# Long cross attentions: load and GpSimd's preparation one stage earlier, small clears, query parts ahead of the keys' low parts

## What was changed

SyncE's loads of the context and GpSimd's part wait for the count s - 1 instead of s. GpSimd rounds the weights first and then writes the value tiles: only the elements that no later copy writes are cleared, instead of the whole tiles. VectorE handles all four query quads before the first low part of the keys.

```diff
             def sp(self, sp, s, ctxT):
-                sp.wait_ge(stage_done, s)
+                sp.wait_ge(stage_done, s - 1)
...
             def pool(self, pool, s):
-                pool.wait_ge(stage_done, s)
-                for v, heads in zip(self.v, self.heads):
-                    pool.memset(v, 0.0)
-                    pool.drain()
-                    for group in heads:
-                        pool.memset(group[:, :, :, HD], 1.0)
-                pool.drain().then_inc(self.v_ones, 1)
-                if self.shared:
-                    pool.tensor_copy(self.halves, const("fold")).then_inc(self.halves_ready, 1)
+                pool.wait_ge(stage_done, s - 1)
                 pool.wait_ge(wp_loaded[self.slot], 64 * self.loads)
                 kv = wp[self.slot][:, 1:2 if self.shared else 3, :, :].rearrange("p a k n -> p (a k) n")
                 pool.tensor_copy(self.w["hi"], kv)
                 pool.drain()
                 pool.tensor_tensor(self.w["lo"], kv, own(self.w["hi"]), ALU.subtract).then_inc(self.w_ready, 1)
+
+                for v, heads in zip(self.v, self.heads):
+                    pool.memset(v[:, KT * self.VW:], 0.0)
+                    if not self.shared:
+                        pool.memset(v[:, FULL * self.VW:FULL * self.VW + HD], 0.0)
+                    groups = v[:, 0:KT * self.VW].rearrange("p (t g w) -> p t g w", t=KT, g=K2)
+                    for g, group in enumerate(heads):
+                        pool.memset(group[:, :, :, HD], 1.0)
+                        if self.shared:
+                            pool.memset(groups[:, :, g, HG * self.VH:], 0.0)
+                pool.drain().then_inc(self.v_ones, 1)
+                if self.shared:
+                    pool.tensor_copy(self.halves, const("fold")).then_inc(self.halves_ready, 1)
                 self.pool_x(pool, 0)
...
                         .then_inc(self.q_ready, 1)
                     dve.drain()
-                    self.dve_k(dve, 0, 0, quad, 4 + quad)
+                for c in range(4):
+                    self.dve_k(dve, 0, 0, c, 4 + c)
```

## What the kernel has to compute

```python
def _L2_xattn_ref(q, k, v, Wq, Wo):          # k = v = ctx_1024, (8, 1601, 256)
    Q = _split(q @ Wq.T, N_HEADS)
    K = _split(k @ Wq.T, N_HEADS)
    V = _split(v @ Wq.T, N_HEADS)            # the same weights for all three
    scores = jnp.einsum('bhqd,bhkd->bhqk', Q, K) / jnp.sqrt(jnp.asarray(d_k, Q.dtype))
    attn = jax.nn.softmax(scores, axis=-1)
    out = jnp.einsum('bhqk,bhkd->bhqd', attn, V)
...
def _L3_xattn_ref(query, key, value, Wq, bq, Wk, bk, Wv, bv, Wo, bo):
    Q = _split_heads(query @ Wq.T + bq)
    K = _split_heads(key @ Wk.T + bk)
    V = _split_heads(value @ Wv.T + bv)
    scores = jnp.einsum('bhqd,bhkd->bhqk', Q, K) / jnp.sqrt(jnp.float32(HEAD_DIM))
    attn = jax.nn.softmax(scores, axis=-1)
    out = jnp.einsum('bhqk,bhkd->bhqd', attn, V)
...
x = x + _L2_xattn_ref(_layernorm(x, axis=-1), ctx_1024, ctx_1024, L2_xattn_Wq, L2_xattn_Wo)
```

## Where the time went without the edit

| what | value |
| --- | --- |
| time, median of 3 (lowest to highest) | 2784.82 us (2783.99 to 2789.31) |
| the profiled execution: time, span | 2784.89 us, 2783.1 us |
| TensorE (PE) busy | 2503.1 us, 90% |
| VectorE (DVE) busy | 1615.2 us, 58% |
| ScalarE (ACT) busy | 1172.8 us, 42% |
| GpSimd (POOL) busy | 297.0 us, 11% |
| load of one half of a batch's context (line 986), 801 KB | 5.6 us from issue to landing |
| clearing of the value tiles (line 1017), 4 times | 13.0 us in all |

### One profiled run, no edit

How to read it: one execution, slowest core, us unless ns; L and a number is a source line. 1 busy time by engine, 2 the same in 40 slices (tenths; PEclk the granted TensorE clock), 3 DMA queues, 4 the chain that set the end, 5 groups by cost and what they waited for, 6 DMA issues and landing times.

```text
span 2783.1 us, 47631 instructions
## 1 busy us (share of the span) xinstructions
PE 2503.1 (90%) x19582; PEld 1897.5 (68%) x19582; DVE 1615.2 (58%) x3283; ACT 1172.8 (42%) x1943; POOL 297.0 (11%) x265
## 2 busy tenths in 40 slices
PE   6999999889888887879899999979997999999678
PEld 3788888545445476568678888757995777777435
DVE  5665564263463556467667777656655666666342
ACT  3333333123232322332256666634333666666421
POOL 1221111000000000110221111010003111111000
PEclk9999999989999889889999999988998999999779
DMA  3000000111001021032100100011211110000232
GB/s 123 24 25 25 25 25 31 50 34 51 22 30 53 0 68 43 16 106 91 48 25 25 49 25 25 2 62 61 92 46 48 36 38 25 25 25 2 72 118 99
DMA packets 74637, 124.74 MB, mean 45 GB/s; under 512 B 5652, under 2 KB 56118, under 8 KB 74423
## 3 DMA queue, kind: packets, MB, share of 16 engines
q1 hardware_dynamic: 74424, 121.69, 12.8%
HBM read 121.16 MB, written 0.52 MB: 44 GB/s over the span
## 4 chain that ended last, share of the span: by engine, by line
PE 61%; issue 17%; DVE 14%; ACT 4%; DVEq 3%; POOL 1%; DMA 1%; POOLq 0%; SPq 0%; ACTq 0%
PE ps L1377 7%; PE ps L878 7%; PE ps L1354 5%; PE ps L896 5%; PE ps L863 4%; PE ps L821 4%; PE ps L864 3%; PE ps L243 2%; PE ps L847 2%; PE ps L251 2%; PE ps L1748 2%; PE ps L365 2%; PE ps L838 1%; PE ps L1365 1%; DVE w L1153 1%
## 5 line engine op out<-in xcount | busy, mean ns | idle before, releaser
L878 PE MATMUL ps<-consts,w 128*128 128x128 f32 (+1 forms) x1664 | 279.3, 281 | 29.9 <-ACT w L1082 14.9
L1145 DVE TENSOR_REDUCE scratch<-ps 128x1 f32<-128x512 f32 (+1 forms) x512 | 262.1, 568 | 44.4 <-PE ps L864 41.6
L1082 ACT ACTIVATE w<-ps 128x512 f32<-128x512 f32 x256 | 153.2, 598 | 273.6 <-PE ps L878 273.6
L1087 ACT ACTIVATE w<-ps,scratch 128x512 f32<-128x512 f32 (+1 forms) x384 | 256.5, 704 | 25.0 <-DVE scratch L1147 18.5
L1153 DVE COPY w<-ps 128x512 f32<-128x512 f32 (+1 forms) x256 | 125.0, 488 | 229.7 <-PE ps L878 229.0
L878 PEld LDWEIGHTS ps<-consts,w 128*128 128x128 f32 (+1 forms) x1664 | 195.3, 140 | 78.3 <-issue 36.6
L365 PE MATMUL ps<-rounded 128*128 128x512 f32 x984 | 239.5, 402 | 8.6 <-issue 5.9
L365 PEld LDWEIGHTS ps<-rounded 128*128 128x128 f32 x984 | 188.6, 195 | 51.6 <-issue 6.3
L1377 PE MATMUL ps<-scratch 128*128 128x256 f32 (+2 forms) x896 | 205.4, 383 | 0.0
L863 PE MATMUL ps<-rounded,hT_rounded 128*128 128x512 f32 (+1 forms) x512 | 201.9, 394 | 2.9 <-POOL rounded L1009 2.4
L821 PE MATMUL ps<-rounded 128*128 128x512 f32 (+1 forms) x768 | 189.9, 386 | 9.2 <-DVE rounded L1124 9.2
(11 more groups left out here) (365 smaller groups left out, 4220.6 us busy)
## 6 DMA issues: line engine op xcount, KB each, us to landing
scratch<-in_ctxT SPq DMA_DIRECT2D x32, 801.0 KB, 5.6
w<-in_w_l SPq DMA_DIRECT2D x16, 1024.0 KB, 7.6
scratch<-in_ctx SPq DMA_DIRECT2D x24, 512.0 KB, 5.5
w<-in_w_l SPq DMA_DIRECT2D x16, 512.0 KB, 4.4
w<-in_w_l SPq DMA_DIRECT2D x27, 256.0 KB, 3.0
scratch<-in_w_l SPq DMA_DIRECT2D x6, 1024.0 KB, 13.1
w<-in_fc_w SPq DMA_DIRECT2D x8, 512.0 KB, 4.5
w<-in_mproj_w SPq DMA_DIRECT2D x4, 1024.0 KB, 8.0
```

What stands on the lines that cost most here:

```text
L878: ins = pe.transpose(ps[0:n, 4, i * P:(i + 1) * P], self.p[J % 2][:, kt * P:kt * P + n], ident)
L1082: act.activation(o, i, ACT.Copy).then_inc(self.pT_act, 1)
L1087: act.activation(self.p[J % 2][:, a:z], ps[:, 0:4, :].rearrange("p a b -> p (a b)")[:, a:z], ACT.Exp, bias=self.st[:, J % 2:J % 2 + 1]).th ...
L1145: dve.tensor_reduce(part[:, c:c + 1], bank(c, self.WIDTHS[c]), AX.X, ALU.max)
```

## Measured

The kernel now needs 0.67% less time.

The changed kernel takes 2768.39 us (median; 2767.65 to 2769.63) against 2785.53 us for the kernel before in the same comparison: a ratio of 0.9933, 95% interval 0.9921 to 0.9944. That is 17.1 us saved by the medians and 18.7 us by the ratio, with an interval of 15.6 to 22.0 us. The profiled execution spans 2765.9 us against 2783.1 us, and both have a granted clock of 0.942 over the whole span.

A forecast was written before the change was run, and what follows sets the result against it. Where the change acts, a serial opening and not TensorE was taken as the limit, with TensorE setting the pace afterwards. 2784.8 - 9 (first opening) - 10 (second) + 0.5 (layer norm) = 2766 us, 2761 to 2773 in 8 of 10 cases.

The forecast's parts named there:

- The main cause: Openings of the two long cross attentions: a serial chain, not TensorE, is the limit; 9 and 10 us go.
- The context rounded 9 us earlier in both attentions: Load and weight rounding start with the norm: context rounded at about 1369 and 2096 rather than 1377.88 and 2105.38.
- The estimate of about 7 us for the two DMAs together: Context load: 5.6 us a DMA by the page, two together perhaps 7 us.
- GpSimd's weights and clears, put at 5 to 6 us: GpSimd before the context rounding: small clears with the weights take about 5 to 6 us, hidden under the load.
- 9 us from the first opening: First long cross attention: low parts stand behind the queries, scores start at about 1390 instead of 1399.1, 9 us saved.
- 10 us from the second opening by the same reckoning: Second long cross attention: scores start at 2120.5 instead of 2130.93, so 10 us saved.
- The layer norm may lose half a microsecond: Norm at the openings: busier GpSimd and DMA may slow it, 0.5 us added to the sum.
- The sum: Whole kernel: 2784.8 - 9 - 10 + 0.5 = 2766 us.
- The other side: Attention behind the openings: shorter idle lowers TensorE's clock; one hundredth costs 25 us, about 2791 us; chance of slower 0.02.

## Afterwards

### Why the prediction was right in its cause, and where its terms missed

**The main cause, shown.** The time went out of the two serial openings, between the start of the norm and the first score of a long cross attention. They took 36.72 and 42.09 us and take 27.36 and 30.48 us, 20.97 us less together, where the timed kernel gained 17.1 us (15.6 to 22.0). The context is the first gate that moved: its rounding starts at the later of the landed load and the end of GpSimd's own preparation, 15.50 and 16.54 us into the norm before and 6.69 and 6.63 us after. The chain through VectorE's context parts, the four query quads (VectorE's split of the queries), the low parts of the keys and the last value products follows. From the rounding's start to the first score it takes 20.67 and 23.85 us instead of 21.22 and 25.55 us, so the earlier rounding gave 8.81 and 9.91 us and the rest of the chain 0.55 and 1.70 us. No two of the three parts bring all of it. Taken out of the changed kernel one at a time, the early start lengthens the openings by 12.2 us, the small clears by 9.2 us and VectorE's order by 9.0 us (ratios to the kernel before 0.9962, 0.9944 and 0.9952, where the changed kernel has 0.9933, 0.9921 to 0.9944). Those add up to 30.4 us, more than the whole gain of 20.97 us, so they are not additive: VectorE's new order put alone into the kernel before gave a ratio of 0.9994 (0.9985 to 1.0004) and openings 0.6 us longer. The early start and the small clears were not tried alone.

**The context rounded 9 us earlier in both attentions: right.** It is the 8.81 and 9.91 us above, measured from the norm's start. The estimate of about 7 us for the two DMAs together was right too: issued at 1365.43, they released GpSimd at 1372.13. GpSimd's weights and clears, put at 5 to 6 us, took about 4 us and hid under the load; GpSimd waited 2.67 and 2.27 us for it. With the load early and GpSimd late, the rounding stood 9.76 and 10.34 us into the norm, and with both late, at 11.93 us, it still waited for the load, so GpSimd's lead alone would not have moved it: both must lead. The second half of this is worked out and was not run.

**9 us from the first opening: right, 9.36.** The times forecast for the end of the last query part, the end of the last low part and the first score, 21.6, 26.2 and 27.6 us into the norm, came out as 21.23, 26.05 and 27.36 us. The order matters there because the low parts need key products, and TensorE makes those only behind the query projection. In the old order with the early context VectorE stood 4.45 us behind its first query quad, waiting for the first key part.

**10 us from the second opening by the same reckoning: undersized, 11.61.** By its own times the forecast was 10.4 us. Of the 1.2 us missing from that, 0.5 us is the rounding, which moved by 9.91 us where 9.4 us were forecast. The other 0.65 us lies behind it: from the rounding to the first score 24.5 us were forecast and 23.85 us measured. The prediction wrote out no terms for this stretch, so the term that missed can't be named with certainty. What differs most in it from the trace before is the clock of the value products at its end. In the kernel before, the last 24 of their 60 matmuls took 5.49 us at a granted clock of 0.50, the lower of its two levels (1.2 GHz):

```profile
2125.64 5.49 PE L847 MATMUL ps<-rounded 128*128 128x256 f32 x24 [1.15 <-DVE rounded L1135]
```

The same 24 took 3.09 us at 1.00 (2.4 GHz) with the early context and VectorE's old order, and all 60 took 7.58 us at 1.00 in the changed kernel. Four kernels in which TensorE had been idle for longer ahead of the 60 had them slower: 8.82 us at a mean clock of 0.81 behind 3.12 us of idle time (big clears put back), 9.84 us at 0.71 behind 5.82 us (new order alone), 9.54 us at 0.74 behind 7.63 us (GpSimd's wait put back), and 8.69 us at 0.82 behind 7.65 us (both waits put back); in the changed kernel the idle time was 1.27 us. The length of the idle time does not order these four. The Trainium skill says in "TensorE: Matmul & The Clock Gate", section "What's actually happening", that the clock's level follows how busy TensorE has been just before, and the trace agrees in that, of these kernels, only the one with the shortest idle time had its 60 matmuls at full clock throughout.

**"The layer norm may lose half a microsecond": undersized as a delay, and without a cost in the openings that shows.** The query projection started 7.28 and 8.02 us into the norm instead of 5.36 and 5.75 us, so 1.92 and 2.27 us later. VectorE's add on 128 x 4 elements took 1.70 and 2.45 us instead of 0.17 us, because GpSimd was busy beside it; with GpSimd's wait put back it took 0.17 us again. From the rounding's start to VectorE's first query quad, however, it took 6.44 and 6.42 us in the changed kernel, and 6.44 and 6.43 us with both waits put back, where nothing is held. So the half microsecond added to the sum was not paid there. But the margin is small. In the second opening VectorE began its context parts right behind the held norm and not behind the rounding, 1.37 us after the rounding's start where it is 1.15 us in the first, and made up for it; the chain that ended last of this opening runs through the norm. With GpSimd moved behind the short operation the hold moved to the norm's next four operations (5.43 us instead of 1.38 us in the second attention), the query projection started 1.40 us later still, and the second opening was 0.80 us longer (27.18 and 31.28 us); with VectorE's old order, the chain of both openings runs through the norm and the query projection. The Trainium skill says in "SBUF — State Buffer", section "Who interferes with whom", that GpSimd and a VectorE operation of the `tensor_scalar` kind with operands in SBUF can need the same port pair, and that the later one waits in full. The traces agree: beside one long clear that began at 1363.54 the VectorE operation ended at 1366.94, 0.02 us behind it.

**The sum.** 18.5 us were forecast and 17.1 us measured, with misses in opposite directions: the openings gave 21.0 us in the profiled executions rather than 19, and of their 20.97 us the spans show 17.2 us (2783.1 - 2765.9), so 3.8 us were lost elsewhere. The changed kernel reached the first of the two norms 3.11 us later and took 0.93 us longer behind the second's first score. The eight profiled executions of this study start that norm between 1361.52 and 1367.17 us, and four executions of the kernel before lie between 2783.99 and 2789.31 us, so a few microseconds of any total are not the change's. That the total came within 2.4 us of the forecast is in part luck. What sets that spread was not tried; the kernel with GpSimd moved behind the norm's short operation, at 2763.91 us the fastest of all, has openings 0.6 us longer than the changed kernel.

**The other side.** A lower granted clock behind the openings would have made the kernel slower. It did not come: the clock was 0.942 over the span in both, and in the 100 us behind the first score 0.98 instead of 0.97 in the first attention and 0.98 both times in the second. Where the clock did change, in the value products above, the shorter idle time went with the higher clock.

### What to carry to other kernels

Where a stage opens on a serial chain, write down for each link the inputs that it waits for and which comes last; moving one input earlier is worth only the distance to the next one, and a part of a change that brings nothing alone (VectorE's order, a ratio of 0.9994) can be worth 9 us beside the others. Work put beside a norm or another chain is not free because its engine was idle: look at the durations of the neighbours, and at whether they lie on the path. Compare stretches from a common event and not only totals, since the start of the first norm, behind code that no edit touches, moved by up to 5.65 us between kernels here.

### What the runs showed of the hardware

A VectorE `tensor_scalar` from SBUF to SBUF was held by GpSimd work on unrelated data: 0.17 us alone, 1.44 us beside a clear, 1.70 us beside a subtraction's end and ten small clears, 2.45 us in the second attention. In the changed kernel it ended at 1369.12, where the last of the back-to-back clears ended at 1369.10, so it was not let in between them:

```profile
1367.42 1.70 DVE L178 TENSOR_SCALAR ln_ve<-ln_mv 128x4 f32<-128x4 f32 x1
...
1368.79 0.31 POOL L1030 MEMSET scratch<- 128x195 f32 x1
1369.22 0.20 ACT L201 ACTIVATE ln_sd<-ln_ve 128x4 f32<-128x4 f32 x1 [8.08 <-DVE ln_ve L178]
```

The norm's statistics (line 173) beside GpSimd's rounding of the weights took 1.40 us for four, as they did without it (1.41 us). The same 60 matmuls cost 7.58 us at a granted clock of 1.00 and 9.84 us at a mean of 0.71.
